# One slot earlier for the second elimination, and other moves in the unit schedule of a gated-delta, attention and MoE kernel

## The edit

The elimination of group 1 begins in slot 41 instead of 42 (`seen`), and with it the transpose of its diagonals (slot 42 instead of 44), their copy, and the powers and scaling on GpSimd (from slot 44 instead of 46). On SyncE the off-diagonal loads of group 0 go ahead of the stores of head 7 and of the Ue load of group 1. On ScalarE the copy of a v unit is made one slot later, and the gate's activation after SiLU. On VectorE `second` of group 0 is issued behind the convolution and elimination steps of slots 45 and 47 instead of ahead of them.

```diff
-            if s in (24, 44):
-                order.append(("n2", s // 44))
+            if s in (24, 42):
+                order.append(("n2", s // 42))
...
         def seen(g):
-            return 19 * g + 23
+            return 18 * g + 23
...
                 inverse_out(0)
                 inverse_in(0)
+                off_diagonal(0)
                 blocks(7)
                 lanes(1)
-                off_diagonal(0)
                 blocks(8)
...
-                    if s in (24, 44):
-                        n2_turn(s // 44)
+                    if s in (24, 42):
+                        n2_turn(s // 42)
...
                     if s < NUNIT:
                         taps(s)
-                    if s - 1 in GATE_AT:
-                        gates(GATE_AT[s - 1])
...
                             square(s - 2)
-                    if v_unit(s - 4) is not None:
-                        copy_v(v_unit(s - 4))
+                    if v_unit(s - 5) is not None:
+                        copy_v(v_unit(s - 5))
+                    if s - 1 in GATE_AT:
+                        gates(GATE_AT[s - 1])
...
-                    if s in (25, 45):
-                        n2_copy(s // 45)
+                    if s in (25, 43):
+                        n2_copy(s // 43)
...
                         square_out(0, (s - 53) // 2)
+                copy_v(5)
...
-                    for g in range(2):
-                        i = s - 26 - 20 * g
-                        if 0 <= i < 4:
+                    g = (s - 26) // NU
+                    if g in (0, 1) and s < 26 + 2 * NU:
+                        i = (s - 26) % NU
+                        if i < 4:
                             powers(g, i)
-                        elif 4 <= i < 6:
+                        elif i < 6:
                             scale_v(g, i - 4)
...
                 for s in range(SLOTS):
                     work = []
-                    if s in (45, 47):
-                        second(0, (s - 45) // 2)
                     if s < NUNIT:
                         work.append(conv(s))
...
                         v.scalar_tensor_tensor(wol[:], wo32, WS, woh[:], ALU.mult, ALU.subtract).then_inc(s_wol, 1)
+                    if s in (45, 47):
+                        second(0, (s - 45) // 2)
```

## What the kernel has to compute

```python
q = short_conv(hidden_states @ Wq, conv_wq)      # 4 taps, then SiLU; 12 heads x 128
k = short_conv(hidden_states @ Wk, conv_wk)
v = short_conv(hidden_states @ Wv, conv_wv)      # 12 heads x 32
beta = sigmoid(hidden_states @ Wb)
g = -exp(A_log) * softplus(hidden_states @ Wa + dt_bias)
def step(S, inp):                                # 64 tokens of each of 16 sequences
    qt, kt, vt, gt, bt = inp
    S = S * exp(gt)
    delta = (vt - kt @ S) * bt
    S = S + kt[:, None] * delta[None, :]
    return (S, qt @ S)
o_n = o * rsqrt(mean(o * o) + NORM_EPS) * norm_w * silu(hidden_states @ Wg)
x = layernorm(x + o_n.reshape(B, T, -1) @ Wo)
```

## Baseline

| what | before |
|---|---|
| time, median of 3 runs (lowest to highest) | 839.12 us (838.47 to 839.44) |
| profiled execution, its time and its span | 839.44 us, 837.7 us |
| TensorE (PE) busy | 714.3 us, 85% |
| VectorE (DVE) busy | 663.0 us, 79% |
| ScalarE (ACT) busy | 516.0 us, 62% |
| GpSimd (POOL) busy | 394.3 us, 47% |
| VectorE busy, 160 to 180, 180 to 200, 200 to 220 us | 14.78, 19.68, 19.31 us of 20 |
| TensorE busy, the same stretches | 19.57, 18.89, 13.57 us of 20 |
| `conv`'s instruction, L1397 | x108, 733 ns each |

### One profiled run, no edit

How to read it: one execution, slowest core, us unless ns; L and a number is a source line. 1 busy time by engine, 2 the same in 40 slices (tenths; PEclk the granted TensorE clock), 3 DMA queues, 4 the chain that set the end, 5 groups by cost and what they waited for, 6 DMA issues and landing times.

```text
span 837.7 us, 19162 instructions
## 1 busy us (share of the span) xinstructions
PE 714.3 (85%) x6950; PEld 478.1 (57%) x6950; DVE 663.0 (79%) x1275; ACT 516.0 (62%) x1531; POOL 394.3 (47%) x433
## 2 busy tenths in 40 slices
PE   3699788899597953787789999999999869999996
PEld 1255355566274742444556666666666547777775
DVE  5979789699878886599999999999999984544343
ACT  4499665666159738767668778777778532422221
POOL 1944364336545466777645555556555661000000
PEclk9999899999778985899999999999999899999999
DMA  6021101510583400333300000000003000000000
GB/s 212 9 70 20 36 11 20 99 24 12 116 269 74 131 27 0 101 102 120 139 2 1 2 0 0 0 0 0 2 2 108 2 0 2 13 8 7 6 7 13
DMA packets 59271, 36.98 MB, mean 44 GB/s; under 512 B 41184, under 2 KB 50240, under 8 KB 59200
## 3 DMA queue, kind: packets, MB, share of 16 engines
q1 hardware_dynamic: 59200, 36.03, 15.3%
HBM read 30.99 MB, written 5.03 MB: 43 GB/s over the span
## 4 chain that ended last, share of the span: by engine, by line
PE 33%; DVE 14%; ACT 6%; issue 4%; POOL 2%; DVEq 0%; ACTq 0%; POOLq 0%
PE scb L1964 3%; PE pv L1984 3%; PE ptb L2091 3%; PE vb L1939 3%; PE ptb L1991 3%; PE pjC L1939 3%; ACT qT L2164 3%; PE scb L2091 3%; PE pjB L1939 2%; ACT kT L2164 2%; PE pjA L2066 2%; PE pjC L2066 2%; PE ptb L1974 2%; PE vb L2066 2%; PE pjB L2066 2%
## 5 line engine op out<-in xcount | busy, mean ns | idle before, releaser
L2294 POOL TENSOR_TENSOR rq<-rq,mhalf 128x4 f32<-128x4 f32 x96 | 110.9, 1155 | 7.5
L1232 POOL TENSOR_TENSOR acc<-acc,far 128x488 f32<-128x488 f32 x54 | 57.9, 1074 | 90.7 <-DVE acc L1397 90.6
L1397 DVE SCALAR_TENSOR_TENSOR acc<-ring,cw,acc 128x504 f32<-128x504 f32 x108 | 79.0, 733 | 16.8 <-ACT far L1016 15.5
L2312 POOL TENSOR_TENSOR sc<-sc,rc 128x512 f32<-128x512 f32 x32 | 33.4, 1043 | 76.3 <-DVE rc L2402 76.3
L723 PE MATMUL ring<-region 128*128 128x512 f16 (+1 forms) x156 | 52.7, 352 | 19.0 <-DVE acc L1397 15.4
L1015 ACT ACTIVATE acc<-ring,cw 128x512 f32<-128x512 f32 x54 | 36.9, 684 | 44.4 <-PE ring L725 43.5
L2342 POOL TENSOR_TENSOR gs_xq<-gs_xq,spare 128x1 f32<-128x1 f32 x8 | 1.5, 191 | 125.0 <-DVE gs_xq L2549 125.0
L724 PE MATMUL ring<-region 128*128 128x512 f16 (+1 forms) x156 | 52.8, 351 | 0.0
L725 PE MATMUL ring<-region 128*128 128x512 f16 (+1 forms) x156 | 52.7, 351 | 0.0
L2164 ACT ACTIVATE qT<-pjA,prm 128x512 f32<-128x512 f32 x32 | 24.9, 778 | 38.0 <-PE pjA L1953 38.0
L1964 PEld LDWEIGHTS scb<-kT,qT 128*64 128x64 f32 x1024 | 32.5, 138 | 24.5 <-ACT kT L2164 21.1
(11 more groups left out here) (363 smaller groups left out, 2285.4 us busy)
## 6 DMA issues: line engine op xcount, KB each, us to landing
region<-in_w SPq DMA_DIRECT2D x8, 512.0 KB, 4.8
region<-in_wproj SPq DMA_DIRECT2D x8, 512.0 KB, 4.6
region<-in_wu SPq DMA_DIRECT2D x4, 704.0 KB, 6.3
gs_xq<-in_w SPq DMA_DIRECT2D x4, 640.0 KB, 4.6
kq<-in_w SPq DMA_DIRECT2D x4, 512.0 KB, 6.9
region<-in_wd SPq DMA_DIRECT2D x4, 512.0 KB, 5.6
ud_dram<-region SPq DMA_DIRECT2D x48, 32.0 KB, 1.7
Ue<-ud_dram SPq DMA_DIRECT2D x3, 512.0 KB, 3.6
```

The lines of the kernel that those rows point to most:

```text
L1232: pool.tensor_tensor(a[:, :, 3:], a[:, :, 3:], f[:, :, 0:T - 3], ALU.add).then_inc(summed, 1)
L1397: i = v.scalar_tensor_tensor(dst, src, cw[:, c, 3 - tap:4 - tap], dst, ALU.mult, ALU.add)
L2294: pool.tensor_tensor(rq[:, c], rq[:, c], mhalf[:], ALU.pow).then_inc(rq_done.sem, 1)
```

## A guess before measuring

VectorE was taken to bound the slots from about 165 to 221 us. Terms of +0.7, +1.1 and +1 us, the others 0, summed to +2.8 us, part of which may vanish in later waits: 841.5 us, range 837.3 to 845.5.

## On the chip

Run time went up by 1.3%.

The changed kernel takes 850.25 us (median of 4 runs, 849.58 to 850.61), the kernel before in the same runs 838.80 us (837.22 to 839.44): ratio 1.0132, 95% interval 1.0094 to 1.0170. That is 11.5 us slower. All 13 runs of the changed kernel on record lie between 844.86 and 855.71 us, median 849.92. The work is the same (19162 instructions, VectorE busy 665.2 us against 663.0, TensorE 717.5 against 714.3); what grew is waiting.

What follows compares the result with a forecast made beforehand.

Steps and rivals of the forecast that it cites:

- VectorE bounds the slots, so its added work is the cost.: From about 165 to 221 us VectorE's convolutions and group 1's elimination run almost without a gap and bound the slots.
- `second` late costs 1 us, perhaps 3.: Slots 45 and 47: TensorE gets the result about 3.3 us later, twice, making projections late for convolutions: 1 us, possibly 3.
- The Ue load comes too late for the gap ahead of slot 41, at about 165 us.: VectorE's 5.65 us idle gap before slot 41's convolution can't be used, because Ue lands at about 165 us.
- The early elimination costs 0.7 and 1.1 us.: On VectorE: slot 41's convolution pushed into the bounded stretch, +0.7 us; one more elimination slice before the last head's products, +1.1 us.
- ScalarE's later copies and gates cost nothing.: On ScalarE the later v copies and gates fall on its idle time: 0 us.
- The earlier end of the elimination gives nothing at the tail.: Elimination ending one slot earlier gains nothing, as head 11's last stores were issued until 220.6 us anyway.
- The other direction: Ue lands near 162 us, the 5.65 us gap takes the elimination's start: about 3 us saved, 836 us; faster: chance 0.18.

## Review

### Why the prediction had the direction right and the size wrong

The forecast was 841.5 us, 837.3 to 845.5, with slower as the likeliest outcome; measured were 850.25 us against 838.80. The main cause is the later place of group 0's `second`: moved alone, it took the kernel from 839.68 to 849.09 us (ratio 1.0082, interval 1.0047 to 1.0118), and with it put back the changed kernel took 842.38 us (ratio 1.0025 instead of 1.0132).

- "VectorE bounds the slots, so its added work is the cost." Right before the change, wrong after it. VectorE was busy for 6.93 of 7 us between 187 and 194 us before, and for 3.36 of 7 us between 188 and 195 us after. There the bound moved to a ring: `second` on VectorE, solve and projection on TensorE, taps on ScalarE, next convolution on VectorE.
- "`second` late costs 1 us, perhaps 3." This is the step that failed, a term of the sum that was mis-sized: alone it measured 6.9 us by the ratio (0.82% of 839.68) and 9.4 us by the medians. In the trace of the changed kernel the stretch from slot 44's convolution to slot 50's, which has both hand-offs in it, took 6.6 us more than before, 30.02 us against 23.44. The mechanism had been named, that TensorE gets the result about 3.3 us later, twice, and its projections then come late. What the estimate lacked is what comes behind the hand-off. The first of the two ends at about 187.5 us; then the solve took 3.03 us, the projection 2.74 us (190.64 to 193.38) and the taps 1.3 us, and slot 47's convolution started at 194.72. VectorE had work for half of these 7.2 us and stood for 3.57. TensorE, after 2.96 us of idling, ran the solve and the projection at 1.2 GHz; the same two took 2.06 and 1.47 us before. So, by an estimate from these rows, 2.2 us of that ring are the clock's. The second hand-off made another gap of 1.52 us.
- "The Ue load comes too late for the gap ahead of slot 41, at about 165 us." Right: the elimination started at 164.99 us, after a wait of 5.36 us.
- "The early elimination costs 0.7 and 1.1 us." Neither shown nor refuted: made alone it measured 840.22 us against 839.68 (ratio 1.0005, 0.9981 to 1.0028), 0.4 us by the ratio, and the interval holds 1.8 us too. Its wait of 5.3 us for the Ue load takes the place of a wait of 5.65 us for a projection, and the other waits grew from 2.2 to 3.1 us.
- "ScalarE's later copies and gates cost nothing." Right as far as was measured: alone 836.37 us against 839.68 (ratio 0.9960, 0.9921 to 0.9999).
- "The earlier end of the elimination gives nothing at the tail." The trace agrees: the inverse's store followed the last head's stores at once, at 230.77 us, in the changed kernel as before (220.70), and everything was 10.1 us late.
- What made the term so large, and the range too narrow, is where the wait stands. With `second` late but its two solves a slot later on TensorE, so that a projection comes ahead of the wait, the kernel took 842.82 us against 840.65 (ratio 1.0028, 1.0003 to 1.0052): TensorE still waited 3.03 us with the lower clock behind it, and VectorE waited 0.49 us at slot 50 and 2.23 us at slot 51, 3.1 us more than before from slot 44 to 51 instead of 6.8 us more.
- A wait that the prediction did not have: in the changed kernel slot 44's convolution waited 3.09 us, and slot 44 was 4.4 us late before the first moved `second`. TensorE had waited 1.35 us for slot 41's late convolution and then ran at a granted clock of 0.50 from 168 to 178 us. With `second` put back this wait was still there; with the off-diagonal loads put back behind the Ue load it was not, and the kernel took 846.90 us against 840.65 (ratio 1.0094). That the loads caused it is not shown.

The other direction was held possible if Ue landed near 162 us. It did not, so that was never tested. With `second` put back 0.25% are left (0 to 0.5% by the interval) for the rest of the change together. The place of the off-diagonal loads is among it, and may cost more together with the late `second` than without it; how it divides is not settled.

### What to carry to other kernels

In a pipeline of in-order queues, ask of every producer moved later which instruction waits for it and what stands behind that instruction in the consumer's queue. Here two waits of TensorE ahead of the next slot's projection cost 6.9 us by the ratio; with the solves a slot later one wait of 3.03 us was left and the loss was 0.28%, 2.4 us. VectorE showed no wait ahead of `second`, so there was nothing for it to gain from moving `second` back.

When a move makes TensorE idle, price its next matmuls at the lower clock too: here a 2.96 us wait was followed by a solve and a projection that took 5.8 us instead of 3.5. It is not so behind every wait: behind the next one, 2.23 us, the solve took its 2.06 us of before.

### What the runs showed that was not expected

The times of one kernel on one chip follow the granted clock: of the 22 runs of the kernel before, the one at a mean clock of 0.935 took 844.24 us and the one at 0.955 took 836.24 us. Within the kernels of this study 0.001 of mean clock went with 0.41 us (an estimate, fitted over all their runs, each kernel's mean taken out). `second` late alone ran at a mean of 0.937 against 0.946. Brought to 0.945 with that slope, the means over the runs are about 840.3 us for the kernel before, 846.1 us with `second` late alone, 848.7 us for the changed kernel (13 runs), 843.4 us for it with `second` put back, 847.0 us for it with the off-diagonal loads put back, 841.1 us with the solves late too (840.6 us for the kernel before on that chip), 841.1 us with the elimination early alone and 840.7 us with ScalarE's order alone. So some two fifths of the loss by `second` go with the lower clock, which TensorE's new waits may themselves have brought, and the gain of ScalarE's order goes with the clock alone.
